# Attention part of a three-stage layer: an early root, another order of jobs, value products in both halves, full rows of scores

## Chip, cores and metric

One core of one Trainium2 chip. The metric is the device time of one execution in microseconds; the median of three executions is compared.

## What is computed

The reference takes 16 sequences of 64 tokens with 512 features (1024 tokens) and adds three stages to a residual. All operands are fp32.

```python
x = x + _L0_xattn_ref(_layernorm(x), ctx_512, Wq, Wkv_expand, Wout)     # 16 heads of 32, causal softmax
x = x + _L0_attn_ref(_layernorm(x), q_a_w, q_a_ln_w, q_b_w, kv_a_w, kv_a_ln_w, kv_b_w, o_w)
x = x + _L0_ffn_ref(_layernorm(x), gate_w, gate_up_proj, down_proj, shared_gate_w, shared_up_w, shared_down_w)

# _L0_attn_ref: 20 heads, 192 features without and 64 with rotary embedding, 64 value features
q_c = _rms_norm(hidden @ q_a_w.T, q_a_ln_w)                 # 192
k_latent = _rms_norm((hidden @ kv_a_w.T)[..., :128], kv_a_ln_w)
scores = einsum('bhqd,bhkd->bhqk', q, k) * scale            # per head, causal mask
ctx = einsum('bhqk,bhkd->bhqd', softmax(scores), v)
out = ctx.reshape(B, S, 20 * 64) @ o_w.T
```

The third stage is a mixture of 64 experts, 6 per token, with a shared expert.

## The kernel before

The 1024 tokens are eight tiles of 128 tokens; each tile holds two sequences `b` of 64 tokens. The two attentions run tile by tile on TensorE (PE), while ScalarE (ACT), VectorE (DVE) and GpSimd (POOL) copy and normalise. Then, from about 515 us, 64 experts run with weights that SyncE (SP) streams in.

The order of the work is one written list, STEPS (L163), from `first_steps`, `period(t)` and `last_steps`. Every engine walks the same list and does its own share of each step, in order. `period(t)` weaves the second attention (MLA) of tile t, the first attention (cross-attention) of tile t+1 and the start of tile t+2. A step is

- a job: one bank of PSUM is filled by TensorE and copied out by one engine. The five banks go round in the order of the jobs, so a job waits until the job five places ahead has been copied (L892, L998). `both` makes two jobs, x (copied by ACT) and y (copied by DVE);
- S: the scores of a unit of heads (L1051). DVE adds the mask, finds the maximum and subtracts it (L679 to L683), ACT takes the exponential (L543);
- R: DVE sums (L687) and inverts (L688), POOL scales the probabilities (L464);
- stat and norm: a layer norm: DVE L653, L654, root on ACT L537, DVE L657, L664.

The jobs of a period that matter here: K0 to K4 (heads' keys into the latent space, L1023 and L1028), Ta and Tb (transposes of the probabilities, L951), Aa and Ab (value products, L1047), v2 (values from the latent, L939), o and o2 (output products, L921 and L945), x2T and xT (transposes L910), k, q and v (cross-attention's keys L898, queries L916, values L903), a (latents of queries and keys, 4 products, L926) and aT (their transposes, L930; copied with the norm's weights, L762). Units a0, a1 have eight heads of the cross-attention; b0, b1, b2 have 8, 8 and 4 heads of MLA.

For job `a`, ACT takes the sums of squares (L578, L579) and two roots (L581, L582). ACT holds one table of functions at a time: exponential and root need different ones, and the loads are put in ahead of the function's instruction. DVE rotates meanwhile (L748 to L752), then inverts the roots (L754) and writes the normalised rows `an` (L755 to L757); only then is the bank of `a` free.

The scores of MLA contract 192 features: 128 from `qc0` (L1072) and 64 from `qc1` (L1076). `qc1` holds those 64 twice, in the lower and the upper half of the partitions, as the even heads' keys stand in the lower half and the odd ones' in the upper. In a value product the probabilities of parity `par` are rows `par`*64 on, and the result goes to partitions `par`*64 on of bank `par`. A matmul in fp32 stands in the trace as two instructions, each with its own load of weights (PEld).

The change touches `period`, `two_banks` (the A part), `scores`, the copies of A jobs, jobs `a`, `aT` and `o2`, and the table `lnw`.

Of the kernel before, what the change touches and what calls it, by code (L numbers as in the profile page):

```python
# [9 lines left out]
P = 128  # L10
# [58 lines left out]
def job(t, *names):  # L69
    return [("job", n, t) for n in names]  # L70
# [27 lines left out]
def period(t):  # L98

    nxt, pre = t + 1 < NT, t + 2 < NT  # L100
    o = score(t + 1, "a0") if nxt else []
    if t:
        o += [("norm", "ln3", t - 1)]
    o += both(t, "K0")
    if nxt:
        o += rest(t + 1, "a0") + score(t + 1, "a1")
    o += both(t, "K1")
    if t:
        o += job(t - 1, "x3T")
    if nxt:  # L110
        o += rest(t + 1, "a1") + job(t + 1, "Ta0")
    o += job(t, "v2_0") + score(t, "b0") + both(t, "K2")
    if nxt:
        o += job(t + 1, "Ta1")
    o += rest(t, "b0") + both(t, "K3")
    if pre:
        o += [("stat", "ln1", t + 2)]
    if nxt:
        o += both(t + 1, "Aa0", "Aa1")
    o += job(t, "v2_1") + score(t, "b1")  # L120
    if pre:
        o += [("norm", "ln1", t + 2)]
    if nxt:
        o += job(t + 1, "o") + [("stat", "ln2", t + 1)]
    o += job(t, "Tb0")
    if nxt:
        o += [("norm", "ln2", t + 1)]
    o += both(t, "K4") + rest(t, "b1") + job(t, "v2_2")
    if nxt:
        o += job(t + 1, "x2T")  # L130
    o += score(t, "b2") + both(t, "Ab0") + job(t, "Tb1") + rest(t, "b2")
    if nxt:
        o += job(t + 1, "a")
    else:
        o += job(t, "gl0")
    o += both(t, "Ab1")
    if pre:
        o += job(t + 2, "xT", "k") + job(t, "Tb2") + job(t + 2, "q") + job(t + 1, "aT") + both(t, "Ab2") + job(t + 2, "v")
    elif nxt:
        o += job(t, "g00", "Tb2", "g01") + job(t + 1, "aT") + both(t, "Ab2") + job(t, "g02")  # L140
    else:
        o += job(t, "u00", "Tb2", "gt0") + [("exps", 0, t)] + job(t, "u01") + both(t, "Ab2") + job(t, "u02") + [("top", 0, t)]
    o += job(t, "o2") + [("stat", "ln3", t)]
    if not nxt:
        o += [("norm", "ln3", t)] + job(t, "d0", "d1", "x3T", "d2", "d3")
    return o
# [28 lines left out]
def build(nc, x, ctxT, consts, wqT, wkvT, woutT, waT, lnw, mw, qrT, wvbT, woT,  # L175
# [5 lines left out]
    with hold:  # L181
# [39 lines left out]
        rot1, rot2, junk = take(DR), take(DR), take(QR + KL)  # L221
        zeros = take(D)
        hid_first = take(SI // P, 512)
        qk = take(4, P)
        kz = take(KD, 4, P)
        mark = used[0]

# [3 lines left out]
        WoT, v2, c2T, kk = take(MH // 2, D), take(MH * DV), take(MH // 2, P), take(MH // 2, 2 * QR)  # L231
        end_attention = max(used[0], end_attention)

        qc0, qc1, klT, krT = (qk[:, k] for k in range(4))

        used[0] = 0
        WgT, WsgT, WsuT = take(KD, E), take(KD, SI), take(KD, SI)
# [37 lines left out]
        std = {n: small[:, 12 + k:13 + k] for k, n in enumerate(LN)}  # L275
        rstd = {n: small[:, 15 + k:16 + k] for k, n in enumerate(LN)}
        ss, rms, rrms = (small[:, 18 + 2 * k:20 + 2 * k] for k in range(3))
        lnw_all = small[:, 24:28]
        mx8, sum8, rsum8 = small[:, 32:40], small[:, 40:48], small[:, 48:56]
        mx, den, rden = (sb(n, [P, 3, 8]) for n in ("mx", "den", "rden"))  # L280

# [35 lines left out]

        def bank_of(name, t):
            return job_bank[NTH["job"][name, t] % JB]

        def wait_filled(eng, name, t):
            n = NTH["job"][name, t]
# [199 lines left out]
        def _(act):  # L522
# [6 lines left out]
            def step(kind, name, t):  # L529
# [13 lines left out]
                    nc.scalar.activation(probs[:, n % 3, 0:w], masked[:, n % 2, 0:w], ACT.Exp, scale=scale_of[name[0]]).then_inc(exp_done[0], 1)  # L543
                elif kind == "job":
                    if name[0] == "A" and name[3] == "x":
                        m, bank = pairs_of(name[1:3]), bank_of(name, t)
                        if name[1] == "a":
                            of = slice(m.start // 2, m.stop // 2)
                            to(cT[0:P // 2, of], bank[0:P // 2, 0:2 * P].rearrange("p (a b) -> p a b", b=P))
                        else:  # L550
                            to(c2T[0:DV, m.start:m.stop], bank[0:DV, 0:len(m) * P].rearrange("p (a b) -> p a b", b=P))
                    elif name[0] == "M" and name[2] == "x":
                        m, heads = int(name[1]), bank_of(name, t)[:, 0:2 * QR].rearrange("p (a b) -> p a b", b=QR)
                        of = slice(2 * m, 2 * m + 2)
# [3 lines left out]
                    elif name[0] == "K" and name[2] == "x":  # L558
                        to(kk[:, 2 * int(name[1])], bank_of(name, t)[:, 0:2 * QR])
                    elif name == "k":  # L560
                        to(flat(kT))
                    elif name == "q":
                        to(flat(qT))
                    elif name == "v":
                        to(v)
                    elif name == "xT":
                        to(flat(xnT))
                    elif name == "x2T":
                        to(flat(x2T))
                    elif name == "x3T":  # L570
                        to(x3nT[:, :, tokens(t)], bank_of(name, t)[:, :].rearrange("p (k t) -> p k t", t=P))
                    elif name[0:2] == "v2":
                        m = pairs_of("b" + name[3])
                        to(v2[:, m.start * P:m.stop * P], bank_of(name, t)[:, 0:len(m) * P])
                    elif name == "a":
                        bank = bank_of(name, t)
                        wait_filled(act, name, t)
                        nc.scalar.activation(junk[:, 0:QR], bank[:, 0:QR], ACT.Square, accum_out=ss[:, 0:1])  # L578
                        nc.scalar.activation(junk[:, QR:QR + KL], bank[:, QR:QR + KL], ACT.Square, accum_out=ss[:, 1:2]).then_inc(rms_sum[0], 1)  # L579
                        act.wait_ge(rms_sum[0], t + 1)  # L580
                        nc.scalar.activation(rms[:, 0:1], ss[:, 0:1], ACT.Sqrt, bias=eps6, scale=1.0 / QR)  # L581
                        nc.scalar.activation(rms[:, 1:2], ss[:, 1:2], ACT.Sqrt, bias=eps6, scale=1.0 / KL).then_inc(rms_std[0], 1)  # L582
                    elif name[0:2] == "gl":
                        to(lgT[0:E], bank_of(name, t)[0:E, :])
                    elif name[0] == "g" and name[1] != "t":
                        wait_filled(act, name, t)
                        hid = (hid_first, hid_second)[int(name[1])]
                        copies(nc.scalar.activation(hid[:, int(name[2])], bank_of(name, t)[:, :], ACT.Silu), name, t)
# [35 lines left out]
        def _(dve):  # L624
# [13 lines left out]
            def step(kind, name, t):  # L638
# [50 lines left out]
                elif kind == "job":  # L689
# [2 lines left out]
                        n, w = NTH["S"][name[1:], t], len(pairs_of(name[1:]))  # L692
                        to(flat(probsT[:, n % 2, 0:w]), bank[:, 0:w * P])
                    elif name[0] == "A" and name[3] == "y":
                        m = pairs_of(name[1:3])
                        if name[1] == "a":
                            of = slice(m.start // 2, m.stop // 2)
                            to(cT[P // 2:, of], bank[P // 2:, 0:2 * P].rearrange("p (a b) -> p a b", b=P))
                        else:
                            to(c2T[DV:, m.start:m.stop], bank[DV:, 0:len(m) * P].rearrange("p (a b) -> p a b", b=P))  # L700
                    elif name[0] == "M" and name[2] == "y":
                        m, heads = int(name[1]), bank[:, 0:2 * QR].rearrange("p (a b) -> p a b", b=QR)
                        of = slice(2 * m, 2 * m + 2)
# [54 lines left out]
                    elif name == "aT":  # L758
                        if t == 0:
                            dve.wait_ge(loaded["lnw"][0], 16)  # L760
                        wait_filled(dve, name, t)
                        copies(nc.vector.tensor_tensor(qk, bank[:, :].rearrange("p (a b) -> p a b", b=P), lnw_all.unsqueeze(2).to_broadcast([P, 4, P]),  # L762
                                                       ALU.mult), name, t)

                elif kind == "top":

# [109 lines left out]
        def _(pe):  # L876
# [10 lines left out]
            def one_bank(name, t):  # L887
# [52 lines left out]
                                      start=True, stop=True)  # L940
                elif name == "o2":
                    loads("wo")
                    ready(*(f"A{u}{half}" for u in B_UNITS for half in "xy"))
                    for k in range(MH // 2):
                        last = mm(bank[:, :], c2T[:, k], WoT[:, k], start=k == 0, stop=k == MH // 2 - 1)  # L945
                elif name[0] == "T":
                    n, w = NTH["S"][name[1:], t], len(pairs_of(name[1:]))
# [43 lines left out]
            def two_banks(name, t):  # L991
# [39 lines left out]
                elif name[0] == "A":  # L1031
# [3 lines left out]
                    for m in range(len(pairs)):  # L1035
                        for b in range(2):
                            for par in range(2):
                                rows = slice(par * SQ, (par + 1) * SQ)
                                if unit[0] == "a":
                                    at, cols = par * DV + m % 2 * XD, m // 2 * P + b * SQ  # L1040
                                    of, w = b * 2 * P + pairs[m] * XD, XD
                                    val = v[rows, of:of + w]
                                else:
                                    at, cols = par * DV, m * P + b * SQ
                                    of, w = pairs.start * P + b * len(pairs) * DV + m * DV, DV
                                    val = v2[rows, of:of + w]
                                last = mm(bank[par][at:at + w, cols:cols + SQ], val, probsT[rows, u % 2, m, b * SQ:(b + 1) * SQ], start=True, stop=True)  # L1047
# [3 lines left out]
            def scores(name, t):  # L1051
# [12 lines left out]
                else:  # L1064
# [4 lines left out]
                    for par in range(2):  # L1069
                        for b in range(2):  # L1070
                            q = slice(b * SQ, (b + 1) * SQ)
                            mm(s_all[q, banks[par], 0:w], qc0[:, q], of[:, :, par * P + b * SQ:par * P + (b + 1) * SQ], start=True, stop=False)  # L1072
                    for b in range(2):
                        for par in range(2):
                            q, rows = slice(b * SQ, (b + 1) * SQ), slice(par * (QR - P), (par + 1) * (QR - P))
                            last = mm(s_all[q, banks[par], 0:w], qc1[rows, q], of[rows, :, 2 * P + b * SQ:2 * P + (b + 1) * SQ], start=False, stop=True)  # L1076
                last.then_inc(scores_ready[0], 1)

            pe.wait_ge(loaded["consts"][0], 16)
# [144 lines left out]
```

## Time and profile before

| | |
|---|---|
| three executions | 846.76 us median (846.68 to 847.88) |
| profiled execution | 847.99 us, span of the instructions 846.2 us |
| PE busy | 796.5 us, 94% of the span |
| DVE, ACT, POOL busy | 46%, 29%, 30% |
| TensorE's clock | 0.992 of full on average |
| one full period (start of `o2` at 195.34 us to the next at 245.97) | 50.6 us |
| attention and shared expert; experts | 0 to about 515 us; 515 to 846 us |

The span is counted from the first instruction; what lies around it is 1.8 us. Busy times of a pipelined engine overlap: the mean duration of a matmul is longer than what it adds to the stream. The chain of waits shows what each piece adds.

### The profile page before, as it was taken

The page shows a single profiled execution, that of the slowest core. Times are in us where ns is not written, and L with a number is a line of the kernel's source. Part 1 is how long each engine was busy: PE and PEld are TensorE (multiplying, and loading weights), DVE is VectorE, ACT ScalarE, POOL GpSimd, SP SyncE. Part 2 cuts the span into 40 slices and gives each one's busy share as a digit, 9 for nine tenths or more (in the row PEclk, how much of TensorE's full clock was granted, in tenths as well). Part 3 has the DMA queues.
Part 4 walks back from the last instruction along what each step waited for, and adds up shares of the span by engine and source line. Part 5 has one row for each costly group of instructions (what it writes and reads, how often), then busy time and mean ns, then how long its engine had stood idle before and what let it go on. Part 6 is the DMA issues. An engine that isn't in the chain of part 4 may idle for free.

```text
span 846.2 us, 15738 instructions
## 1 busy us (share of the span) xinstructions
PE 796.5 (94%) x6176; PEld 559.2 (66%) x6176; DVE 388.8 (46%) x875; ACT 248.4 (29%) x462; POOL 256.3 (30%) x221
## 2 busy tenths in 40 slices
PE   5899999999999999999999999999999999999981
PEld 4667667666767757675654466787788777777750
DVE  1557374673737657374346852342333323323324
ACT  2335344261534525234221301222222212212200
POOL 2201112112121201110001423565655555555430
PEclk9999999999999999999999999999999999999996
DMA  9741000000000000030000706999999999999848
GB/s 341 273 170 57 1 14 2 14 2 13 2 2 13 2 13 2 1 100 33 13 1 13 273 1 233 371 322 331 325 328 340 335 325 318 334 326 335 272 102 280
DMA packets 46918, 131.86 MB, mean 156 GB/s; under 512 B 8690, under 2 KB 10226, under 8 KB 46864
## 3 DMA queue, kind: packets, MB, share of 16 engines
q1 hardware_dynamic: 32672, 106.16, 33.8%
q0 software_dynamic: 14192, 24.94, 13.0%
q8 instruction: 39, 0.64, 0.3%
q14 instruction: 15, 0.12, 0.0%
HBM read 114.53 MB, written 24.90 MB: 165 GB/s over the span
## 4 chain that ended last, share of the span: by engine, by line
PE 78%; DMA 14%; DVE 3%; ACT 2%; issue 2%; SPq 1%; POOL 0%; DVEq 0%; POOLq 0%; ACTq 0%
PE s_all L1118 13%; DMA arena<-experts_w 10%; PE job_bank L945 8%; PE job_bank L1023 7%; PE job_bank L980 5%; PE job_bank L1131 5%; PE job_bank L1028 4%; PE job_bank L921 3%; PE job_bank L916 3%; PE job_bank L1047 3%; PE job_bank L1134 3%; PE job_bank L926 2%; PE job_bank L988 2%; PE s_all L1072 2%; PE job_bank L939 2%; PE job_bank L951 2%
## 5 line engine op out<-in xcount | busy, mean ns | idle before, releaser
L1118 PE MATMUL s_all<-arena 128*128 128x128 f32 x1536 | 182.9, 276 | 4.3 <-ACT arena L603 2.8
L1118 PEld LDWEIGHTS s_all<-arena 128*128 128x128 f32 x1536 | 176.5, 192 | 7.3 <-issue 5.0
L502 POOL DMA_INDIRECT sums<-arena x63 | 99.9, 1585 | 122.2 <-DVE arena L834 81.5
L464 POOL TENSOR_TENSOR arena<-arena,rden 128x512 f32<-128x512 f32 (+1 forms) x40 | 38.2, 956 | 324.3 <-DVE rden L688 324.3
L533 ACT COPY arena<-job_bank 128x512 f32<-128x512 f32 (+3 forms) x146 | 71.0, 503 | 87.9 <-PE job_bank L916 28.2
L493 POOL DMA_INDIRECT arena<-x3n_rows,arena x64 | 67.2, 1049 | 41.3 <-issue 35.7
L642 DVE COPY arena<-job_bank 128x384 f32<-128x384 f32 (+4 forms) x120 | 67.8, 570 | 18.7 <-PE job_bank L1028 10.0
L603 ACT COPY arena<-job_bank 128x512 f32<-128x512 f32 x64 | 37.4, 586 | 122.0 <-PE job_bank L1104 121.8
L613 ACT ACTIVATE arena<-s_all 64x384 f32<-64x384 f32 x64 | 31.0, 484 | 143.7 <-PE s_all L1118 143.7
L945 PE MATMUL job_bank<-arena 128*128 128x512 f32 x160 | 70.6, 596 | 0.0
L834 DVE TENSOR_SCALAR arena<-job_bank,arena 128x512 f32<-128x512 f32 x64 | 45.1, 746 | 55.2 <-PE job_bank L1134 31.2
L1023 PEld LDWEIGHTS job_bank<-arena 128*128 128x128 f32 x480 | 56.7, 191 | 9.2 <-issue 8.9
L1023 PE MATMUL job_bank<-arena 128*128 128x128 f32 x480 | 62.6, 280 | 0.0
L1131 PE MATMUL job_bank<-arena 128*128 128x512 f32 x128 | 60.3, 593 | 1.4 <-issue 1.4
L945 PEld LDWEIGHTS job_bank<-arena 128*128 128x128 f32 x160 | 29.9, 190 | 37.7 <-issue 37.3
L821 DVE TENSOR_TENSOR arena<-arena,s_all 64x256 f32<-64x256 f32 x32 | 13.5, 423 | 85.6 <-ACT arena L613 85.6
L743 DVE TENSOR_TENSOR x_all<-x_all,job_bank 128x512 f32<-128x512 f32 x16 | 11.0, 687 | 76.5 <-PE job_bank L945 67.2
L543 ACT ACTIVATE arena<-arena 128x512 f32<-128x512 f32 (+1 forms) x40 | 23.5, 588 | 75.5 <-DVE arena L683 75.5
L1104 PEld LDWEIGHTS job_bank<-cst,arena 128*128 128x128 f32 x256 | 28.3, 141 | 25.8 <-issue 24.6
L472 POOL TENSOR_TENSOR arena<-arena,cst 128x512 f32<-128x512 f32 x32 | 32.3, 1041 | 37.1 <-ACT arena L533 37.1
L980 PE MATMUL job_bank<-x3nT,arena 128*128 128x512 f32 x96 | 43.6, 600 | 0.0
L1104 PE MATMUL job_bank<-cst,arena 128*128 128x128 f32 x256 | 40.2, 280 | 1.7 <-DVE x_all L740 1.1
(126 smaller groups left out, 1049.5 us busy)
## 6 DMA issues: line engine op xcount, KB each, us to landing
arena<-experts_w SPq DMA_DIRECT2D x64, 640.0 KB, 10.6
arena<-experts_w SPq DMA_DIRECT2D x64, 512.0 KB, 7.5
arena<-mw SPq DMA_DIRECT2D x5, 960.0 KB, 15.8
arena<-woT SPq DMA_DIRECT2D x1, 2560.0 KB, 11.2
sums<-arena SPq DMA_DIRECT2D x8, 256.0 KB, 10.4
x3n_rows<-arena SPq DMA_DIRECT2D x8, 256.0 KB, 2.0
sums<-x_all SPq DMA_DIRECT2D x2, 1024.0 KB, 9.2
arena<-sums SPq DMA_DIRECT2D x2, 1024.0 KB, 7.0
```

Of the source, the lines that this page charges most:

```text
L464: nc.gpsimd.tensor_tensor(p, p, rden[:, n % 3, 0:heads].unsqueeze(2).to_broadcast([P, heads, SQ]), ALU.mult).then_inc(norm_done[0], 1)
L493: nc.gpsimd.indirect_dma_start(gx[:, e % G], None, x3n_rows, bass.IndirectOffsetOnAxis(row_of[:, e:e + 1], 0), bounds_check=TOK - 1, oob_i ...
L502: nc.gpsimd.indirect_dma_start(sums[e % 2], bass.IndirectOffsetOnAxis(row_of[:, e:e + 1], 0), eo[:, e % G], None, bounds_check=TOK - 1, oo ...
L533: copies(nc.scalar.copy(dst, bank_of(name, t)[:, :] if src is None else src), name, t)
L642: copies(nc.vector.tensor_copy(dst, bank_of(name, t)[:, :] if src is None else src), name, t)
L834: nc.vector.tensor_scalar(eo[:, r % G], eo_bank[r % 2][:, :], w, None, ALU.mult).then_inc(eo_ready[0], 1)
L945: last = mm(bank[:, :], c2T[:, k], WoT[:, k], start=k == 0, stop=k == MH // 2 - 1)
L980: last = mm(bank[:, :], w[:, k, m * P:(m + 1) * P], x3nT[:, k, h * 512:(h + 1) * 512], start=k == 0, stop=k == KD - 1)
L1023: mm(bank[par][:, of], MT[:, m + par, of], klT, start=c == 0, stop=False)
L1104: last = nc.tensor.transpose(turn_bank[r % 2][:, k * P:(k + 1) * P], gx[:, r % G, k * P:(k + 1) * P], ident)
L1118: last = mm(gu_bank[r % 2][:, m * P:(m + 1) * P], w[:, k, m], gxT[:, r % 2, k * P:(k + 1) * P], start=k == 0, stop=k == KD - 1)
L1131: mm(eo_bank[par][:, :], hid_e[:, (2 * q + par) % 4, 0:P], w_pair[q][:, of:of + D], start=True, stop=False)
```

## The change

Four edits in the attention part.

1. Job `a` on ACT: ahead of the wait for the bank, a root of a constant is taken into an unused column (`root_ahead`).
2. `period`: norm ln2 follows its statistics at once and K4 comes ahead of Tb0; x2T ahead of v2_2; Ab2 ahead of aT; v of tile t+2 behind o2 and ln3's statistics. `o2` waits for Ab0 and Ab1 at its start and for Ab2 only ahead of its ninth product (of ten).
3. A jobs: the second sequence's (b = 1) products write the other half of the partitions, `(par + b) % 2`. Each A job is then copied in two instructions, one per sequence, half as wide; the copy for b = 1 reads one half of the partitions and writes the other.
4. Scores: the last 64 features are used as 128 rows, of which the other parity's 64 are zero. `qk` gets a fifth block: `qz[0]` has the lower, `qz[1]` the upper half filled, the rest multiplied by zeros in `lnw` (now five columns). Job `aT` on DVE gets one more instruction for it. The order of the loops becomes parity outside, sequence inside.

```diff
     if nxt:
-        o += job(t + 1, "o") + [("stat", "ln2", t + 1)]
-    o += job(t, "Tb0")
-    if nxt:
-        o += [("norm", "ln2", t + 1)]
-    o += both(t, "K4") + rest(t, "b1") + job(t, "v2_2")
+        o += job(t + 1, "o") + norm(t + 1, "ln2")
+    o += both(t, "K4") + job(t, "Tb0") + rest(t, "b1")
     if nxt:
         o += job(t + 1, "x2T")
-    o += score(t, "b2") + both(t, "Ab0") + job(t, "Tb1") + rest(t, "b2")
+    o += job(t, "v2_2") + score(t, "b2") + both(t, "Ab0") + job(t, "Tb1") + rest(t, "b2")
...
     if pre:
-        o += job(t + 2, "xT", "k") + job(t, "Tb2") + job(t + 2, "q") + job(t + 1, "aT") + both(t, "Ab2") + job(t + 2, "v")
+        o += job(t + 2, "xT", "k") + job(t, "Tb2") + job(t + 2, "q") + both(t, "Ab2") + job(t + 1, "aT")
...
     o += job(t, "o2") + [("stat", "ln3", t)]
+    if pre:
+        o += job(t + 2, "v")
...
-        qc0, qc1, klT, krT = (qk[:, k] for k in range(4))
+        qc0, klT, krT, qz = qk[:, 0], qk[:, 2], qk[:, 3], (qk[:, 1], qk[:, 4])
...
+        def values(name, t, par, b):
+
+            m, half, q = pairs_of(name[1:3]), (par + b) % 2 * DV, slice(b * SQ, (b + 1) * SQ)
+            dst, of = (cT, slice(m.start // 2, m.stop // 2)) if name[1] == "a" else (c2T, slice(m.start, m.stop))
+            src = bank_of(name, t)[half:half + DV, 0:(of.stop - of.start) * P].rearrange("p (a t) -> p a t", t=P)
+            return dst[par * DV:(par + 1) * DV, of, q], src[:, :, q]
...
+                        wait_filled(act, name, t)
+                        for b in range(2):
+                            dst, src = values(name, t, 0, b)
+                            last = nc.scalar.copy(dst, src)
+                        copies(last, name, t)
...
                         bank = bank_of(name, t)
+
+                        nc.scalar.activation(root_ahead, eps6, ACT.Sqrt)
                         wait_filled(act, name, t)
...
+                        nc.vector.tensor_tensor(qk[:, 0:4], bank[:, :].rearrange("p (a b) -> p a b", b=P),
+                                                lnw_all[:, 0:4].unsqueeze(2).to_broadcast([P, 4, P]), ALU.mult)
+                        copies(nc.vector.tensor_scalar(qz[1], bank[:, P:2 * P], lnw_all[:, 4:5], None, ALU.mult), name, t)
...
-                    ready(*(f"A{u}{half}" for u in B_UNITS for half in "xy"))
+                    ready(*(f"A{u}{half}" for u in B_UNITS[0:2] for half in "xy"))
                     for k in range(MH // 2):
+                        if k == pairs_of("b2").start:
+                            wait_copied(pe, *((f"Ab2{half}", t) for half in "xy"))
...
-                                    at, cols = par * DV, m * P + b * SQ
+                                    at, cols = (par + b) % 2 * DV, m * P + b * SQ
...
-                    for b in range(2):
-                        for par in range(2):
-                            q, rows = slice(b * SQ, (b + 1) * SQ), slice(par * (QR - P), (par + 1) * (QR - P))
-                            last = mm(s_all[q, banks[par], 0:w], qc1[rows, q], of[rows, :, 2 * P + b * SQ:2 * P + (b + 1) * SQ], start=False, stop=True)
+                    for par in range(2):
+                        for b in range(2):
+                            q = slice(b * SQ, (b + 1) * SQ)
+                            last = mm(s_all[q, banks[par], 0:w], qz[par][:, q], of[:, :, 2 * P + b * SQ:2 * P + (b + 1) * SQ], start=False, stop=True)
```

## Rows read from the trace of the kernel before

**Rows 1.** The page, part 1: TensorE's busy time.

```profile
PE 796.5 (94%) x6176; PEld 559.2 (66%) x6176; DVE 388.8 (46%) x875; ACT 248.4 (29%) x462; POOL 256.3 (30%) x221
```

**Rows 2.** Waits, TensorE: who waited for whom: us in total, times, longest.

```profile
PE job_bank L951 <- DVE arena L757: 6.7, 6, 1.1
...
PE s_all L1072 <- ACT arena L533: 0.2, 1, 0.2
```

**Rows 3.** Chain, 194 to 246 us, tile 3: start, duration, what; from `Tb1` on.

```profile
233.06 0.59 PE job_bank L951 x4
233.65 2.60 PE job_bank L926 x8
...
239.89 0.44 PE job_bank L951 x2
```

**Rows 4.** Instructions of L581: count, ns min/median/max, first and last start.

```profile
L581 ACT ACTIVATE small<-small,cst x8: 294/294/296, 50.2 to 390.0; 128x1 f32<-128x1 f32 x8
L581 ACT ACT_TABLE_LOAD  x7: 1283/1283/1283, 84.9 to 388.7; - x7
```

**Rows 5.** Chain, 40 to 105 us, tile 0: end of `a`, start of `aT`.

```profile
49.44 0.02 issue
...
52.12 0.63 PE job_bank L930 x4
```

**Rows 6.** Groups by form, ACT: busy us, mean ns, idle before.

```profile
L533 ACT COPY arena<-job_bank 64x256 f32<-64x256 f32 x24 | 8.1, 361 | 9.7 <-PE job_bank L1047 9.7
```

**Rows 7.** Chain, 194 to 246 us: the period's pieces that the change touches.

```profile
195.34 8.78 PE job_bank L945 x20
...
213.00 0.09 issue
213.08 1.08 PE s_all L1072 x8
...
222.25 0.86 PE s_all L1072 x8
223.12 0.59 PE s_all L1076 x8
...
227.34 0.44 PE job_bank L951 x4
...
232.13 0.93 PE job_bank L1047 x32
...
244.34 0.61 PE job_bank L1047 x16
244.95 1.01 PE job_bank L903 x8
```

**Rows 8.** Chain, 346 to 470 us: `Aa0` with `Aa1`, and `o2` of period 6.

```profile
371.77 1.24 PE job_bank L1047 x64
...
401.03 8.58 PE job_bank L945 x20
```

**Rows 9.** Timeline, 227 to 233.2 us: start, duration; DVE, then POOL.

```profile
228.93 0.66 DVE L642 COPY arena<-job_bank 128x512 f32<-128x512 f32 x1
229.50 0.15 DVE L657 RECIPROCAL small<-small 128x1 f32<-128x1 f32 x1
229.69 0.55 DVE L664 TENSOR_SCALAR arena<-x_all,small 128x512 f32<-128x512 f32 x1
230.15 0.55 DVE L642 COPY arena<-job_bank 128x384 f32<-128x384 f32 x1
230.62 0.68 DVE L687 TENSOR_REDUCE den<-arena 128x8 f32<-128x512 f32 x1
231.33 0.20 DVE L688 RECIPROCAL rden<-den 128x8 f32<-128x8 f32 x1
...
231.61 1.04 POOL L464 TENSOR_TENSOR arena<-arena,rden 128x512 f32<-128x512 f32 x1 [11.19 <-DVE rden L688]
```

**Rows 10.** Timeline, period 7: POOL, then TensorE, at `Tb1`.

```profile
428.94 1.04 POOL L464 TENSOR_TENSOR arena<-arena,rden 128x512 f32<-128x512 f32 x1 [6.68 <-DVE rden L688]
...
430.13 0.63 PE L951 MATMUL job_bank<-cst,arena 128*128 128x128 f32 x4
```

More of the change, by code:

```diff
@@ L223, in build @@
         hid_first = take(SI // P, 512)
-        qk = take(4, P)
+        qk = take(5, P)
         kz = take(KD, 4, P)
@@ L277, in build @@
         ss, rms, rrms = (small[:, 18 + 2 * k:20 + 2 * k] for k in range(3))
-        lnw_all = small[:, 24:28]
+        lnw_all, root_ahead = small[:, 24:29], small[:, 29:30]
         mx8, sum8, rsum8 = small[:, 32:40], small[:, 40:48], small[:, 48:56]
@@ L545, in step @@
                     if name[0] == "A" and name[3] == "x":
[L546 to L551, printed above, removed]
+                        wait_filled(act, name, t)
[3 more added lines that the diff above has]
+                        copies(last, name, t)
                     elif name[0] == "M" and name[2] == "x":
@@ L694, in step @@
                     elif name[0] == "A" and name[3] == "y":
[L695 to L700, printed above, removed]
+                        wait_filled(dve, name, t)
+                        for b in range(2):
+                            dst, src = values(name, t, 1, b)
+                            last = nc.vector.tensor_copy(dst, src)
+                        copies(last, name, t)
                     elif name[0] == "M" and name[2] == "y":
@@ L761, in step @@
                         wait_filled(dve, name, t)
-                        copies(nc.vector.tensor_tensor(qk, bank[:, :].rearrange("p (a b) -> p a b", b=P), lnw_all.unsqueeze(2).to_broadcast([P, 4, P]),
-                                                       ALU.mult), name, t)
+                        nc.vector.tensor_tensor(qk[:, 0:4], bank[:, :].rearrange("p (a b) -> p a b", b=P),
+                                                lnw_all[:, 0:4].unsqueeze(2).to_broadcast([P, 4, P]), ALU.mult)
+                        copies(nc.vector.tensor_scalar(qz[1], bank[:, P:2 * P], lnw_all[:, 4:5], None, ALU.mult), name, t)
                 elif kind == "top":
@@ L1039, in two_banks @@
                                 if unit[0] == "a":
-                                    at, cols = par * DV + m % 2 * XD, m // 2 * P + b * SQ
+                                    at, cols = (par + b) % 2 * DV + m % 2 * XD, m // 2 * P + b * SQ
                                     of, w = b * 2 * P + pairs[m] * XD, XD
@@ L1072, in scores @@
                             mm(s_all[q, banks[par], 0:w], qc0[:, q], of[:, :, par * P + b * SQ:par * P + (b + 1) * SQ], start=True, stop=False)
-                    for b in range(2):
-                        for par in range(2):
-                            q, rows = slice(b * SQ, (b + 1) * SQ), slice(par * (QR - P), (par + 1) * (QR - P))
-                            last = mm(s_all[q, banks[par], 0:w], qc1[rows, q], of[rows, :, 2 * P + b * SQ:2 * P + (b + 1) * SQ], start=False, stop=True)
+                    for par in range(2):
+                        for b in range(2):
+                            q = slice(b * SQ, (b + 1) * SQ)
+                            last = mm(s_all[q, banks[par], 0:w], qz[par][:, q], of[:, :, 2 * P + b * SQ:2 * P + (b + 1) * SQ], start=False, stop=True)
                 last.then_inc(scores_ready[0], 1)
@@ L1200 @@
     lnq, lnk = a(L0_attn_q_a_ln_w), a(L0_attn_kv_a_ln_w)
+    none = np.zeros(2 * P - QR, np.float32)
     arrays = {
@@ L1209 @@
         "waT": np.concatenate([a(L0_attn_q_a_w), a(L0_attn_kv_a_w)], 0).T,
-        "lnw": np.stack([lnq[0:P], np.concatenate([lnq[P:], lnq[P:]]), lnk, np.ones(P, np.float32)], 1),
+        "lnw": np.stack([lnq[0:P], np.concatenate([lnq[P:], none]), lnk, np.ones(P, np.float32), np.concatenate([none, lnq[P:]])], 1),
         "mw": head_weights(qb[:, :DN], kvb[:, :DN]), "qrT": rope_weights(qb[:, DN:]),
```

## Prediction

> **What bounds the kernel now.** First the page's busy times: TensorE is busy for 94% of the span [rows 1]; no other engine comes near, so an edit counts where it shortens TensorE's stream or one of its waits. Second the waits of TensorE: in the attention part one repeats, six times at up to 1.1 us: the transposes of L951 wait for L757 [rows 2]. Third the chain of waits, read for tile 3 (one of eight periods, about 50.6 us long; the other full ones look alike). It is TensorE after TensorE, but for one place: product `a` ends at 233.65 + 2.60 = 236.25, and `Tb2` starts at 239.89 [rows 3], 3.64 us later. `Tb2` is the fifth job after `a` and takes its bank, so it waits for the squares, a table load, the roots and four DVE operations. The expert part, from about 515 us on, is untouched; its first weight load is released by `d3` of this part, so I let it move as a whole with the attention part's end.
>
> **The root ahead (A).** The table load of L581 occurs seven times at 1.28 us, for tiles 1 to 7 [rows 4]. Tile 0 has no such load, as the root's table is already in place; there `a` ends at 49.44 and `aT`, which waits for the same L757, starts at 52.12: 2.68 us [rows 5]. That is the chain which the change leaves everywhere. Tile 0 also shows that the squares run with the root's table, without a load of their own. The new root stands on ACT behind the copy of `Ab0x` and ahead of the wait for `a`. In the 3.19 us from 233.06 to 236.25, while TensorE does `Tb1` and `a` [rows 3], ACT has two copies of 0.36 [rows 6], the load of 1.28 and a root of 0.29 [rows 4]: 2.3 us, so it is hidden; without that cover each 0.1 us late would cost 0.1. What is late next? TensorE itself needs 3.64 - 1.1 = 2.5 us for `Ab1`, `xT` and `k`, and 2.1 after the change (next part), so `a`'s chain still ends last and the gain is 3.64 - 2.68 = 0.96; the issue gap in tile 0 was 0.1 longer than in the others, so up to 1.07. I take 1.0. Six tiles have this wait (tiles 1 to 6, in periods 0 to 5): 6.0 us off.
>
> **Value products in the other half (V).** Before, both sequences of a parity go to one tile of 64x64 of the array, so two tiles work at a time: 32 instructions in 0.93 us, 29 ns each [rows 7]. The cross-attention's, 64x32, spread over four positions by `m % 2`: 64 in 1.24 us, 19 ns each with a change of shape in it [rows 8]. The change gives the `b` units four positions too. The last 64 rows of scores use the same four and take 0.59 us for eight instructions of 256 columns, half the time per column of L1072 (0.86 for as many on two positions) and a change of shape besides [rows 7]. So I halve the 0.93 to 0.47. For the `a` units, which would go from four to eight positions, no row shows more than four; gains from none to half (0.23 for `Aa1`; `Aa0` ends in a wait for K3's copy), and I take none, the row of 64 in 1.24. What the halving is worth depends on place. `Ab1` in periods 0 to 5 runs ahead of `Tb2`, which waits for `a`'s chain: nothing. `Ab0` runs ahead of `Tb1`, below: nothing. `Ab2` is on the path: 0.61 for 16 instructions [rows 7] becomes 0.38. In periods 6 and 7, without that wait, `Ab1` gives 0.46 and `Ab2` 0.23: 1.4 us off together (E).
> The Trainium skill, TensorE: Matmul & The Clock Gate, section Wait — 56ns, not 53.3ns?, states that start to start never drops below about 25 ns however small a matmul is. By that rule the 32 products would take 0.80 instead of 0.47, an estimate. The row of 64 in 1.24 us, 19 ns each, speaks against it.
>
> The copies of the values become two of half the size each, 0.36 us on ACT [rows 6] and somewhat more on DVE, in place of one. They add some 0.2 us per copy. `o` starts behind `v2_1` and `Sb1`, over 2 us after the last `Aa` product; `o2` now asks for `Ab2` at its ninth product only, behind some 7 of its 8.6 us. I cost them at nothing. The added DVE operation in `aT` is smaller than the 0.55 us of L664 [rows 9] and lies beside `o2`.
>
> **Order by shape (B).** A change of the shape in which the array is used costs time: four transposes take 0.44 after full products and 0.59 after 64x64 ones [rows 3, 7], so 0.15; the 20 products of `o2` take 8.78 behind `v` and 8.58 behind full ones [rows 7, 8], so 0.20. Around `o2` the order `aT, Ab2, v, o2, Sa0` becomes `Ab2, aT, o2, v, Sa0`: `aT` +0.15, `Ab2` as before, `o2` -0.20, `v` as before at 1.01 [rows 7], `Sa0` -0.15 since it has `v`'s shape. That is 0.20 off, and with `Ab2`'s 0.23, 0.43. Moving `v` does more at the next place: `Sb0` waits for ACT's copy of K1 [rows 2], shown as 0.09 of issue and 1.08 instead of the 0.86 of `Sb1` [rows 7], 0.31 together. That copy hangs on DVE's work from the end of `o2` on. With `v` in between TensorE comes 0.86 later; DVE less so, since it has `o2`'s addition and statistics to do before `Sa0` in any case. So the wait goes. Sum 0.74 per period, six periods: 4.4 us off. ACT's copy of `v` now stands ahead of its load for the next exponentials, but that load still ends before DVE has `Sa0` masked.
> The Trainium skill, TensorEngine Tiling (Array Packing), section Key Properties, says that a change of tiling mode drains TensorE; by that rule, too, fewer changes pay, and the 0.15 above agrees.
>
> **Full rows for the scores (C).** Eight instructions of 64x64 on four positions, 0.59 with a change of shape, become eight of 128x64 on two. That is L1072's own form: 0.86 [rows 7]. So 0.27 more for each of `Sb0` and `Sb1`, 16 of them: 4.3 us added. For `Sb2` (128 columns) the terms are under 0.1, and `Ab0` now pays a change of shape of 0.15; both vanish in what follows.
> A rule against this edit stands in the same page, section When to Use Tiling: with a contraction of up to 64, tile by rows. By it the undone tiling costs twice the array time, and the rows agree.
>
> **Tb0 behind K4 (D).** DVE now does `norm ln2`, `K4y`, the copy of `Tb0`, then the sums of `b1` (L687). Before, the copy of `Tb0` (228.93) lay in DVE's wait for ln2's root. Counted in old times: L664 starts at about 229.56 instead of 229.69, since its reciprocal need not stand behind that copy; `K4y` 0.46 later at 230.02, the copy of `Tb0` 0.47 later at 230.49, L687 0.61 later at 231.10 (before 230.62), L688 at 231.81, POOL at 232.09 and done at 233.13 [rows 9]. In period 7 the same `Tb1` already waits for POOL: its end at 429.98, the first transpose at 430.13 [rows 10], 0.15 later; and the four then take 0.63. So `Tb1` starts at 233.28 and is done at 233.91, where it was 233.65 [rows 3]: 0.26 later. TensorE itself is ready at about 232.68 (5.72 us of work from 227.34 to 233.06 [rows 3, 7], less 0.46 for `Ab0`, with small terms), so it waits some 0.6 us there. In period 7 the same count gives 0.28. Sum 8 x 0.26 = 2.1 us added. `x2T` comes just as ln2 is done; a short stall lies in the same wait.
>
> **Sum.** A -6.0, B -4.4, E -1.4, C +4.3, D +2.1: -5.4 us. The profiled execution took 847.99 us (span 846.2), 1.2 above the median of 846.76; on it the sum gives 842.6, on the median 841.4.
>
> **Rivals.**
> 1. Four positions don't help products of 64 columns (issue or weight loads limit them at 29 ns). For: no row has this very form. Against: the 19 ns of 64x32. `Ab2` and period 6 and 7 lose their gains, 2.8 us: 844.2. Chance 0.12.
> 2. A floor at 25 ns per start: `Ab2` gains 0.07, `Ab1` 0.13. Of the 2.8 us 0.8 stays: 843.4. The page on TensorE gives that floor. Chance 0.07.
> 3. `Tb1` doesn't wait for POOL, because DVE or POOL turn round faster than counted. Then `Ab0`'s gain shows: -0.38 instead of +0.26, eight times, 5.1 us: 836.3. Against: DVE's order is written out and its rows leave little room. Chance 0.10.
> 4. The root ahead brings nothing: its load isn't over when `a` comes, or is not put ahead of the wait. A is then 0, and the rest sums to +0.6: 847.4, within 0.2%. Chance 0.05.
> 5. Slower: the early root drives out the table that the squares use, so that each `a` pays a load for them and a second for the roots. One mechanism, in place of A: +1.28 six times, 7.7 us, on +0.6: 855.1. It decides as soon as the squares load at all. Against: tile 0's squares have no load [rows 4, 5]. Chance 0.03.
>
> **How the numbers follow.** The forecast has 0.63. A measurement here tells about 0.2%, 1.7 us, from no change. Faster: 0.63 + 0.12 + 0.07 + 0.10 = 0.92; same 0.05; slower 0.03. The range runs from 836.0 (rival 3, or the `a` units' gain of up to 1.9 with parts of it) to 844.6 (rival 1 with a few tenths for the executions' own spread).
>
> **What would show it.** Right: no table load between squares and roots; `a`'s end to `Tb2` 2.6 to 2.7 us; L1047 x32 near 0.47; L1076 at 0.86; `o2` at 8.6; `Sb0` without a wait; a new wait of L951 for POOL of about 0.6 us per period; a period of about 49.7 us. Wrong: L1047 still at 0.93, `Tb1` without a wait, or copies of two halves that hold up `o`.

## The result

The changed kernel took 841.33 us (median; 840.61 to 841.67), the kernel before 847.32 beside it; the ratio to the kernel before is 0.9919 (95% interval 0.9897 to 0.9941), which is 6.9 us, while the two medians lie 6.0 apart. Forecast were 841.4 and a gain of 5.4. Beside the last group of experiments the changed kernel took 841.06, ratio 0.9916 (0.9895 to 0.9937). The profiled execution has a span of 839.2 us against 846.2: 7.0 less, the same as the ratio says. So the gain is 1.5 us over the forecast by the ratio and the spans, and 0.6 over it by the medians. That 841.4 was met to 0.1 us is luck: the median of before lay 0.6 higher in this comparison than the one the forecast started from, and that made up for the difference.

TensorE's busy time and its value products, groups by line of the changed kernel (busy us, mean ns, idle before; before: 34.2 us busy for the same products):

```profile
L1056 PE MATMUL job_bank<-arena 64*64 64x64 f32 (+1 forms) x1152 | 22.1, 224 | 4.7 <-DVE arena L649 3.0 <-ACT arena L539 1.7
```

The waits of TensorE in the changed kernel, 90 to 400 us (us in total, times, longest). They answer to [rows 2], of which the first line counts the whole execution; between 90 and 400 us it was 5.5 us in five waits, the longest 1.1:

```profile
PE job_bank L960 <- DVE arena L763: 2.5, 5, 0.5
PE job_bank L960 <- POOL arena L470: 1.8, 6, 0.3
PE job_bank L1056 <- ACT arena L539: 1.4, 6, 0.3
```

`Tb2` (L960) waits up to 0.5 instead of 1.1 for `a`'s bank; the scores' wait for K1's copy is gone; `Tb1` (L960 too) waits for POOL; and `Aa1` waits for the copy of K3x. One period of the changed kernel in the chain of waits, 188 to 245 us (start, duration, what):

```profile
191.22 8.59 PE job_bank L954 x20
...
209.54 0.86 PE s_all L1081 x8
210.41 0.86 PE s_all L1085 x8
...
216.50 0.49 ACT arena L539
216.99 0.14 issue
217.12 0.46 PE job_bank L1056 x29
...
220.32 3.65 PE job_bank L928 x8
...
228.71 1.05 POOL arena L470
229.76 0.14 issue
229.90 0.63 PE job_bank L960 x4
230.52 2.60 PE job_bank L933 x8
...
235.39 0.27 DVE arena L763
...
235.70 0.44 PE job_bank L960 x2
236.14 3.57 PE job_bank L923 x32
239.71 0.39 PE job_bank L1056 x16
240.10 0.59 PE job_bank L937 x4
```

The reader sees: from `a`'s end (230.52 + 2.60 = 233.12) to `Tb2` at 235.70 are 2.58 us, where [rows 3] have 3.64; no table load stands in between. `Ab2` is 0.39 for 0.61, `o2` 8.59 for 8.78 [rows 7]. The scores' second part is 0.86 for 0.59. From `o`'s end (220.32 + 3.65 = 223.97) the chain leaves TensorE, goes over ln2, the two copies, b1's sums and POOL, and comes back at `Tb1`. The next `o2` starts 49.47 us after this one; before it was 50.63.

The comparisons below use, beside the medians, **the stretch**: from the first instruction of tile 0's `a` to that of tile 7's `o2`. It leaves out the first weights' arrival and the experts, where the profiles differ for reasons that aren't the edit's. It is 400.76 us before and 394.04 changed, 6.72 less; in a second profile of the changed kernel 394.08.

### The profile page after: what moved, and what is told of

Read it like the earlier page. It is cut to its first block, busy times and chain, and to the rows that moved or that the text cites. A ratio compares the mean times of both kernels' runs of the same rounds, so it can differ in the third digit from the quotient of the medians.

```text
span 839.2 us, 15848 instructions
## 1 busy us (share of the span) xinstructions
PE 789.0 (94%) x6176; PEld 555.6 (66%) x6176; DVE 398.4 (47%) x923; ACT 257.3 (31%) x510; POOL 256.3 (31%) x221
## 4 chain that ended last, share of the span: by engine, by line
PE 75%; DMA 13%; DVE 6%; issue 2%; ACT 2%; POOL 1%; SPq 1%; DVEq 0%; POOLq 0%; ACTq 0%
PE s_all L1127 14%; DMA arena<-experts_w 10%; PE job_bank L954 8%; PE job_bank L1032 6%; PE job_bank L989 5%; PE job_bank L1140 5%; PE job_bank L928 3%; PE job_bank L923 3%; PE job_bank L1037 3%; PE job_bank L1143 3%; PE job_bank L933 3%; PE job_bank L997 2%; PE job_bank L1113 2%; PE job_bank L946 2%; PE job_bank L960 2%; PE s_all L1072 2%
## 5 line engine op out<-in xcount | busy, mean ns | idle before, releaser
L539 ACT COPY arena<-job_bank 128x512 f32<-128x512 f32 (+3 forms) x106 | 55.1, 525 | 75.4 <-PE job_bank L923 27.7
L649 DVE COPY arena<-job_bank 128x512 f32<-128x512 f32 (+1 forms) x80 | 46.5, 590 | 13.4 <-PE job_bank L1037 10.6
L831 DVE TENSOR_TENSOR arena<-arena,s_all 64x128 f32<-64x128 f32 x32 | 9.3, 290 | 68.9 <-ACT arena L620 68.9
```

Source lines behind the costliest of these rows:

```text
L539: copies(nc.scalar.copy(dst, bank_of(name, t)[:, :] if src is None else src), name, t)
L649: copies(nc.vector.tensor_copy(dst, bank_of(name, t)[:, :] if src is None else src), name, t)
```

## The experiments

Each is one edit of the changed kernel where nothing else is said.

| kernel | median, us | ratio to before (95%) | stretch, us | a full period, us |
|---|---|---|---|---|
| before | 847.32 | | 400.76 | 50.6 |
| changed | 841.33 | 0.9919 (0.9897 to 0.9941) | 394.04 | 49.47 |
| without the root | 848.69 | 0.9999 (0.9980 to 1.0019) | 400.58 | 50.57 |
| values in one half | 845.94 | 0.9977 (0.9964 to 0.9990) | 399.00 | 50.02 |
| 64 rows | 835.74 | 0.9849 (0.9824 to 0.9875) | 389.27 | 48.93 |
| sums first | 839.79 | 0.9898 (0.9873 to 0.9923) | 391.94 | 49.29 |
| v before o2 | 843.46 | 0.9943 (0.9918 to 0.9967) | 397.04 | 49.93 |
| Tb0 first | 839.00 | 0.9879 (0.9827 to 0.9931) | 391.22 | 49.13 |
| 64 rows and Tb0 first | 832.93 | 0.9823 (0.9799 to 0.9846) | 386.20 | 48.54 |
| 64 rows and sums first | 834.60 | 0.9836 (0.9808 to 0.9864) | 386.76 | 48.71 |
| before, root alone | 841.72 | 0.9925 (0.9903 to 0.9947) | 394.34 | 49.56 |
| before, values alone | 842.29 | 0.9935 (0.9910 to 0.9960) | 395.73 | 50.06 |

**Without the root.**

```diff
-                        nc.scalar.activation(root_ahead, eps6, ACT.Sqrt)
```

> The changed kernel without the early root. Theory: the load of 1.28 us is back between squares and roots of tiles 1 to 7, and Tb2 waits for it in periods 0 to 5. There the time from the end of a to Tb2 goes from about 2.6 back to 3.6 us: six times 0.95 to 1.0, and nothing at the seventh, which has no such wait: +5.8 us, 847.1. Rival: every load counts in full, 7 x 1.28 = 9.0 us, 850.3. Rival: other work hides it, 841.3.

The stretch grew by 6.54 us, and the whole gain of the change is gone with it (ratio 0.9999). In the chain of waits of this kernel, 190 to 245 us:

```profile
233.81 2.60 PE job_bank L931 x8
236.41 0.02 issue
...
237.13 1.28 ACT L586
...
239.75 0.27 DVE arena L761
240.02 0.04 issue
240.06 0.44 PE job_bank L958 x2
```

From `a`'s end at 236.41 to `Tb2` at 240.06: 3.65 us, as before, and with the shorter value products TensorE now waits up to 1.6 of them. The theory holds, at some 1.09 per period rather than 0.95 to 1.0: the longer issue gap of tile 0 [rows 5] belongs to `aT` there, not to this chain.

**The root alone, on the kernel before.**

```diff
+                        nc.scalar.activation(root_ahead, eps6, ACT.Sqrt)
                         wait_filled(act, name, t)
```

(and the unused column `root_ahead` taken from `small`.)

> The kernel before with the early root as its one edit. Theory: from the end of a to Tb2 3.64 us becomes 2.58, in six periods; TensorE has 2.5 us of work there, so its wait goes to under 0.1: -6.4 us against the kernel before. Rival: without the shorter value products TensorE's own work there is the bound already, gain under 3 us.

The stretch went from 400.76 to 394.34, -6.42, as expected, and between 90 and 400 us no wait of the transposes (L952 in this kernel) for `a`'s chain is left in the list. This one line gives nearly what the whole change gives.

**The value products in one half again.**

```diff
-            m, half, q = pairs_of(name[1:3]), (par + b) % 2 * DV, slice(b * SQ, (b + 1) * SQ)
+            m, half, q = pairs_of(name[1:3]), par * DV, slice(b * SQ, (b + 1) * SQ)
...
-                                    at, cols = (par + b) % 2 * DV + m % 2 * XD, m // 2 * P + b * SQ
+                                    at, cols = par * DV + m % 2 * XD, m // 2 * P + b * SQ
...
-                                    at, cols = (par + b) % 2 * DV, m * P + b * SQ
+                                    at, cols = par * DV, m * P + b * SQ
```

> The changed kernel with the value products of both sequences in the parity's own half again (the two copies per job stay). Theory, by place: Ab2 +0.23 in eight periods, Aa1 +0.21 in eight, Ab1 +0.46 in periods 6 and 7 alone, since Tb2's wait for a's chain covers it in the six others, Ab0 +0.46 less the 0.37 that Tb1 waits for POOL, eight times: 1.8 + 1.7 + 0.9 + 0.7 = +5.1 us, 846.4. Rival: all of it counts wherever it stands, (0.46 + 0.46 + 0.23 + 0.21) x 8 = +10.9 us, 852.

The stretch grew by 4.96 us, against 10.9 if each product counted in full. Chain of waits of this kernel, 190 to 245 us:

```profile
217.62 0.60 PE job_bank L1056 x32
218.22 0.05 issue
218.27 0.68 PE job_bank L1056 x30
...
230.34 1.08 PE job_bank L1056 x32
231.41 0.59 PE job_bank L960 x4
...
234.58 1.08 PE job_bank L1056 x32
...
241.19 0.61 PE job_bank L1056 x16
```

`Ab0`, `Ab1`, `Ab2` and `Aa1` take 1.08, 1.08, 0.61 and 0.68. The first two have a change of shape of 0.15 in them, so 0.93 without it; all four are the times of before. `Tb1` follows `Ab0` at once: `Ab0` now fills the time that was the wait for POOL. A full period costs 0.55 more, made of 0.22 (`Ab2`), 0.22 (`Aa1`, in periods 0 to 6; the eight of the expectation counted one too many) and the 0.1 by which `Ab0` outgrows that wait; period 6, where `Ab1` isn't covered, costs 1.00 more.

**The value products alone, on the kernel before.** The edit is the one above in reverse, for both kinds of units, with the two copies per job; its last part is

```diff
-                                    at, cols = par * DV, m * P + b * SQ
+                                    at, cols = (par + b) % 2 * DV, m * P + b * SQ
```

> The kernel before with the value products in both halves (and their two copies) as its one edit. Theory, by place: Ab0 -0.46 in periods 0 to 6, Ab2 -0.23 and Aa1 -0.21 in eight, Ab1 -0.46 in periods 6 and 7 alone, since Tb2 waits for a's chain in the others, where L951's wait for L757 grows by 0.46 to about 1.6 us: -3.2 - 1.8 - 1.7 - 0.9 = -7.6 us. Rival: all of it counts wherever it stands: -10.9 us.

A miss: -5.03 in the stretch instead of -7.6. Waits of TensorE, 90 to 400 us:

```profile
PE job_bank L956 <- DVE arena L762: 7.8, 5, 1.6
PE job_bank L956 <- POOL arena L471: 1.3, 6, 0.2
PE job_bank L1052 <- ACT arena L540: 1.2, 5, 0.3
PE job_bank L950 <- DVE arena L704: 0.4, 2, 0.2
```

`Tb2`'s wait grew to 1.6 as expected. What I had left out is the second line: `Tb1` waits for POOL even in the old order of jobs once `Ab0` is short. The old order left just enough work to hide b1's way over DVE and POOL, so `Ab0` gives some 0.25 at most. The fourth line is new too: `o2`, right behind `v`, waits for DVE's second copy of `Ab2`, 0.2 at most and some 0.6 over six periods. With 0.25 for `Ab0`, these waits and seven places of `Aa1` instead of eight, the count by place comes to about -5.3, near the -5.03.

**The scores' last rows as 64 rows.**

```diff
-                    for par in range(2):
-                        for b in range(2):
-                            q = slice(b * SQ, (b + 1) * SQ)
-                            last = mm(s_all[q, banks[par], 0:w], qz[par][:, q], of[:, :, 2 * P + b * SQ:2 * P + (b + 1) * SQ], start=False, stop=True)
+                    for b in range(2):
+                        for par in range(2):
+                            q, rows = slice(b * SQ, (b + 1) * SQ), slice(par * (QR - P), (par + 1) * (QR - P))
+                            last = mm(s_all[q, banks[par], 0:w], qz[0][rows, q], of[rows, :, 2 * P + b * SQ:2 * P + (b + 1) * SQ], start=False, stop=True)
```

(and `aT` without its second instruction, `lnw` with the 64 weights twice.)

> The changed kernel with the scores' last 64 rows as 64 rows again, on four positions, and one instruction less in aT. Theory: full rows cost 0.27 in each of Sb0 and Sb1, and Sb2 with Ab0 lie in Tb1's wait: -4.3 us, 837.0. Rival: full rows save a drain or a change of shape somewhere, so that taking them back gains nothing or costs: 841.3 or more.

It is the fastest of the single edits: ratio 0.9849, the stretch 4.77 us shorter, each full period 0.54. The 0.27 is the cost of one unit of scores, and a period has two on the path, as expected (16 x 0.27 = 4.3). Most of what goes beyond the 4.3 lies in tile 0: there `K0` had to wait for the longer copy of `aT`, which in the changed kernel (chain of waits, 48 to 58.5 us) shows as

```profile
52.43 1.01 PE s_all L1072 x8
53.44 0.14 issue
53.58 1.58 PE job_bank L1032 x12
```

and, 7 us later, in a first part of `Sb0` of 1.06 us instead of 0.86 (chain of waits, 55 to 94 us):

```profile
61.05 1.06 PE s_all L1081 x8
62.11 0.86 PE s_all L1085 x8
```

With 64 rows neither is there: 0.19 and 0.20 us. That the second also comes from the added instruction is argued from the trace and not tested by itself, as this run takes out the rows and the instruction together: DVE has the instruction (0.34 us at 53.14) ahead of masking the next scores, and ACT's exponential, behind which the copy of K1 stands, starts 13.68 us after `a` (59.97 - 46.29) against 13.05 with 64 rows. What `Sb2` and `Ab0` gain goes into `Tb1`'s wait for POOL, which grows from up to 0.3 to up to 0.5 us.

**b1's sums ahead of the copy of Tb0.**

```diff
-    o += both(t, "K4") + job(t, "Tb0") + rest(t, "b1")
+    o += both(t, "K4") + rest(t, "b1") + job(t, "Tb0")
```

> The changed kernel with the step of b1's sums ahead of Tb0, so that DVE sums b1 before it copies Tb0; TensorE's order is unchanged. Theory: POOL gets b1 0.6 us sooner and Tb1's wait of 0.37 us (0.7 in period 7) goes: 7 x 0.35 + 0.6 = -3.0 us, 838.3; Ab0 still finds Tb0 copied just in time. Rival: the wait only moves, to Ab0 for the late copy of Tb0 or to the next place: 841.3.

The wait for POOL went as expected, but the stretch shrank by 2.10 and not by 3.0; a period by 0.18 and not 0.37. The chain of waits, 214 to 238.5 us, shows what is late next:

```profile
228.97 0.42 ACT arena L549
229.38 0.25 ACT arena L555
...
229.65 0.37 ACT arena L555
230.02 0.02 issue
230.03 1.28 ACT L583
...
231.33 0.20 ACT small L583
...
231.54 0.42 ACT arena L585 x2
```

The squares (L585) start right behind the early root: from the exponential of b2 over the two copies of `Ab0x`, the load and the root, ACT is now the one that ends last. Its cover, TensorE's `Ab0`, `Tb1` and `a`, had been long enough only with the wait for POOL in it. In a full period `Tb1` comes 0.38 sooner than in the changed kernel (38.46 for 38.84 us behind the start of `o2`), and from `Tb1` to `Tb2` 0.20 of it is lost again. Periods 6 and 7, where nothing waits for `a`'s chain, keep the whole: 0.34 and 0.68.

**v before o2.**

```diff
-        o += job(t + 2, "xT", "k") + job(t, "Tb2") + job(t + 2, "q") + both(t, "Ab2") + job(t + 1, "aT")
+        o += job(t + 2, "xT", "k") + job(t, "Tb2") + job(t + 2, "q") + job(t + 1, "aT") + both(t, "Ab2") + job(t + 2, "v")
```

> The changed kernel with aT, Ab2, v, o2 in the old order again (o2 still asks for Ab2 at its ninth product). Theory: two changes of shape come back (0.20), and with v behind o2 gone TensorE reaches Sb0 before ACT has copied K1, which costs the 0.31 of before: six times 0.5, +3.1 us against the changed kernel. Rival: the chain DVE - ACT to K1's copy is no longer late in this kernel, so that only the shapes count: +1.2 us.

+3.00 in the stretch, as expected, where shapes alone would give 1.2. One wait of `Sb0` for ACT is in the list again (waits of TensorE, 90 to 400 us):

```profile
PE s_all L1079 <- ACT arena L537: 0.3, 1, 0.3
```

In the other periods it is spread: `Sb0` starts 1.13 us behind the start of `v2_0` in period 4 (261.51 to 262.64 us), where the changed kernel has 0.91.

**Tb0 ahead of K4.**

```diff
-        o += job(t + 1, "o") + norm(t + 1, "ln2")
-    o += both(t, "K4") + job(t, "Tb0") + rest(t, "b1")
-    if nxt:
-        o += job(t + 1, "x2T")
-    o += job(t, "v2_2") + score(t, "b2")
+        o += job(t + 1, "o") + [("stat", "ln2", t + 1)]
+    o += job(t, "Tb0")
+    if nxt:
+        o += [("norm", "ln2", t + 1)]
+    o += both(t, "K4") + rest(t, "b1") + job(t, "v2_2")
+    if nxt:
+        o += job(t + 1, "x2T")
+    o += score(t, "b2")
```

> The changed kernel with Tb0 ahead of K4, ln2's norm behind Tb0, and v2_2 ahead of x2T, as before. From the end of o to Tb1 TensorE then has 5.5 us of work and no wait, against 5.9 with one. Theory: Tb1 comes 0.43 sooner, but the root ahead then isn't through when a ends (on ACT 4.0 us pass from the end of Sb2 to the squares, on TensorE 3.8 to the end of a), so that 0.3 us per period is left, -2.4 us in all. Rival: the order by shape pays for itself and this costs 0.15 per period, +1.2 us.

-2.82 in the stretch. TensorE works without a pause from `o` to `Tb1`, which comes 0.48 sooner in a full period. The squares again start right behind the early root, and 0.13 is lost there.

**Both losing edits undone.**

> The changed kernel with the scores' last 64 rows as 64 rows and with the old order Tb0, K4, v2_2, x2T: both losing edits undone. Theory: Sb0 and Sb1 give 0.54 per period as they did alone; Tb2's time is then set by ACT's work from the end of Sb2, which comes 0.06 sooner than with the order alone: about 0.9 per period against the changed kernel, from the start of tile 0's a to o2 of tile 7 some 386.9 us instead of 394.0: -7.1, about 834 us. Rival: the two gains hide each other, no faster than the rows alone, 389.3 us in that stretch.

> The changed kernel with the scores' last 64 rows as 64 rows and b1's sums ahead of the copy of Tb0. Theory: 0.54 per period from the scores; of the 0.5 us that Tb1 waited in the kernel with the rows alone, 0.2 is left as a gain, as the root isn't through when a ends: from a of tile 0 to o2 of tile 7 about 387.4 us, -6.6 against the changed kernel. Rival: no faster than the rows alone, 389.3 us.

The stretches are 386.20 and 386.76 us (386.9 and 387.4 were expected). The first is the fastest kernel of the study: 832.93 us, 0.9823 (0.9799 to 0.9846) of before, 8.1 us under the changed kernel's 841.06 of the same group. Its waits of TensorE, 90 to 400 us:

```profile
PE job_bank L962 <- DVE arena L766: 2.9, 5, 0.6
PE job_bank L1058 <- ACT arena L542: 1.4, 6, 0.3
PE job_bank L962 <- POOL arena L473: 1.3, 6, 0.2
```

**The changed kernel again.**

> The changed kernel itself, beside the two above. Theory: the stretch from a of tile 0 to o2 of tile 7 takes 394.0 us again within 0.1; what differs between executions lies before it (the first weights) and in the experts.

394.08 us, 0.04 from the first profile.

## Why the prediction was right, and where it wasn't

| step | forecast, us | measured by | us |
|---|---|---|---|
| A, root ahead | -6.0 | taken out; alone on before | -6.5; -6.4 |
| V and E, value products (`Ab2`; periods 6 and 7) | -1.4 and -1.4 | in one half again | -5.0 |
| B without `Ab2`, order around `o2` | -3.0 | v before o2 | -3.0 |
| C, full rows | +4.3 | 64 rows (the old order of its loops with them) | +4.8 |
| D, Tb0 behind K4 | +2.1 | Tb0 first | +2.8 |
| sum | -5.4 | the stretch | -6.7 |

(The -1.4 for `Ab2` is 0.23 in six periods, a part of the forecast's B. The experiments' effects are taken each alone and overlap in `Tb1`'s wait, so their sum, -6.9, need not be the whole's -6.7, though it comes near.)

**A** stood: the chain that took 2.68 us in tile 0 takes 2.58 in tile 4, and taking the root out costs 1.07 to 1.11 per period, so the gain is at the upper end of the 0.96 to 1.07 given. Its cover was thinner than forecast. The forecast set 2.3 us of ACT's work against 3.19 of TensorE's, 0.9 to spare; it left out the exponential of b2, which starts 0.49 behind `Tb1` (229.90) and stands ahead of ACT's two copies. Timeline of ACT in the changed kernel, 230.3 to 233.8 us:

```profile
230.39 0.42 ACT L549 ACTIVATE arena<-arena 128x256 f32<-128x256 f32 x1 [0.57 <-DVE arena L690]
...
232.76 0.20 ACT L583 ACTIVATE small<-cst 128x1 f32<-128x1 f32 x1
233.14 0.33 ACT L585 ACTIVATE arena<-job_bank 128x192 f32<-128x192 f32 x1 [0.18 <-PE job_bank L933]
```

The root is done at 232.96, 0.16 before `a` is (233.12). That is why each edit that brings `Tb1` forward runs into the root.

**V** was mis-sized at one term. The forecast took no gain for the `a` units, as no row showed more than four positions at work. Eight do work: in the changed kernel `Aa1` takes 0.46 us for its 32 instructions, from the first start to the last end, where it took 0.67 to 0.68; between the first and the last start lie 0.24 us instead of 0.46. No change of shape is in it, as `Aa0` ahead has the same. That is 0.21 in seven periods, 1.5 us, and with the 0.4 that A gave more and the 0.4 that tile 0 lost it makes -6.9 of the -5.4; the stretch says -6.7, and the 0.2 between them isn't explained. `Aa0` gained nothing, as said, since `Aa1` waits for the copy of K3x. That the products with 64 columns would halve, from the scores' row with four positions, was right: `Ab2` takes 0.39 for its 16, and in period 6 `Ab1`, which nothing covers there, takes 0.62 for its 32 (chain of waits, 340 to 400 us):

```profile
381.47 0.62 PE job_bank L1056 x32
```

Both include a change of shape of 0.15; without it they are 0.24 for 16 and 0.47 for 32, 15 ns each. Rivals 1 and 2 fall. By the rule of the Trainium skill, TensorE: Matmul & The Clock Gate, section Wait — 56ns, not 53.3ns?, 32 of them would take at least 0.80, an estimate; the trace disagrees, and the measurement decides. The two copies per job were costed at nothing. No run takes them out by themselves; in the changed kernel no product waits for them between 90 and 400 us [the list of waits].

**B** stood: 0.20 for shapes and 0.31 for `Sb0`'s wait, measured together at 3.0 us for the six.

**C** stood at 0.27 per unit. The forecast costed the added DVE instruction in `aT` at nothing, beside `o2`. That cover is missing in tile 0, where it showed as 0.19 us at `K0` and 0.20 at `Sb0`.

**D** stood in kind and size: the forecast had `Tb1` 5.94 us behind `o`'s end (233.28 - 227.34), and it came at 5.93 (229.90 - 223.97). The wait for POOL in it is 0.3 us in a full period and not the 0.6 forecast: TensorE is ready 5.6 us behind `o` and not 5.34, since the stall at `x2T` (0.13) and the change of shape of `Ab0` (0.15) lie there. They cost nothing. But D's price against the old order was taken from a `Tb1` that kept the old, long `Ab0`. Beside a short `Ab0` the old order would have been faster still, which is why undoing it gives 2.8 and not 2.1. The miss on the values alone comes of the same gap in the account: what a short `Ab0` gives in the old order of jobs, before `Tb1` waits for POOL there too, was not worked out.

Rival 3 (no wait for POOL) is refuted by the chain; rivals 4 and 5 by the 2.58 us without a load between squares and roots (job `a` still has seven loads, all ahead of the early root, and none at the squares).

So the change is a sum of edits of both signs: the root (-6.5), the values and the order around `o2` help; the full rows and the order K4, Tb0 cost 7.6 us taken singly, and undoing both leaves 832.93.

## To carry to other kernels

Look for a table load between a wait and the instruction that needs it: one dummy call ahead of the wait took a load of 1.28 us out of the chain here, worth 1.06 us in each of six periods, and it alone on the kernel before gave 6.4 us, where the whole change gives 6.7. Then look at what now ends last: here the dummy call itself has 0.16 us to spare. Small products that sit in one half of the array can be spread over both, but only where the job behind them isn't waiting for something else; count each place for itself. And full rows in place of row tiling save a change of shape, but cost the second half of the array: here 0.27 us net for each unit of scores.

## What the runs showed of the hardware that I had not expected

Eight positions of 64x32 work at once: the 32 instructions (16 fp32 products) of `Aa1` start within 0.24 us, in half the 0.46 that they need on four. And the stretch repeats to 0.04 us between the two profiles of the changed kernel, while over the profiles of this study the start of `a` in tile 0 lies anywhere between 45.4 and 48.4 us, and what follows the stretch takes 396.6 to 399.4. So the spread of the executions probably comes from the first weights and from what lies behind the attention part; each kernel but one has a single profile, so that isn't shown.
